# Row sum kept per batch on the vector engine, expert weights in four loads, gated second layers added up in one group

## The chip, the cores and the metric

The kernel runs on one core of a Trainium2 chip. The metric is the device time of one execution in microseconds (us); the number to be predicted is the median over several executions.

## What is computed

Two layers act on x, 3125 rows of 256 features in float32. Each has three blocks: a graph block (sparse neighbour sums over 53125 edges), a linear attention ("mix") block with a feed-forward part, and a block of experts. The change touches mostly the expert block of layer 1, which is the end of the program. There one pair of experts serves all rows:

```
m      = mean over the 3125 rows of xn          # xn: x, normalized without gain and offset
probs  = softmax(m @ Wr + br), capped by a capacity, softmax again
e0, e1, g0, g1 = the two largest and their gates
y_j    = gelu(xn @ W1[e_j] + b1[e_j]) @ W2[e_j] + b2[e_j]      # 256 -> 512 -> 256
x      = x + layernorm(xn + g0*y_0 + g1*y_1) * gamma + beta
```

## The kernel before, in words

Each engine has its own instruction stream, written out by hand and tied to the others by named semaphores; nothing schedules it. Rows stand as 25 tiles of 125 rows (`TP`), which are taken in 5 batches (`NB`) of 5 tiles (`BT`). `X` holds the running rows, `XN` the normalized ones, both in on-chip memory. In layer 0 the experts are chosen row by row: 64 blocks of 128 rows go through a loop that loads one expert's packed weights per block (`in_L0_experts`, rows of 2052 floats: 1024 of the first layer, 1024 of the second, 4 of bias) into `wexp`. Layer 1's experts are packed likewise.

The last graph hop, `hop(4)`, is TensorE work (L829): for each of 25 row tiles 25 products of a 125x125 block with a 125x256 tile. Between its groups the mix block of layer 1 is threaded in (`mixes`, `mix2`; L674 is its transposed projection), batch by batch. VectorE's part of a batch ends with `gnn_norm`, `add_out` and `norm` (L1422), whose last instructions write `XN` (L1034). Then it evacuates the next tile (L1391) and goes on to the next batch's `mix2` (L1101), for which it waits until ScalarE has written `pT` (L489).

When all five batches are normalized, the last layer begins. TensorE adds all 25 tiles up by a product with ones (L956, bank 0). VectorE scales by 1/3125 (L1426), TensorE transposes the result (L960), ScalarE copies it out (L620), and TensorE makes the eight routing logits (L965). VectorE and ScalarE in turn do the two softmaxes. Semaphore `routed` lets the SyncE queue (SP) read the two expert numbers and issue four transfers, for each expert its whole weights (L372) and its `b2` (L373). TensorE, ScalarE and VectorE each wait for all four (`L1_experts_in` at 64) before they do anything else; on TensorE this wait stands ahead of the transposes of batch 0 (L972).

Then for each batch: eight hidden chunks of 128 features (`ff_hidden`, L674; chunks 0 to 3 belong to the first expert) into two alternating PSUM places, ScalarE's Gelu of each (L639), and two second layers (`ff_second`, L986), one for each expert. VectorE adds each with its gate (L1464, L1466), then `b2` (L1468), takes statistics (L1012, L1015), subtracts the mean and multiplies by gamma (L1026), scales and adds beta (L1032), adds to `X` (L1048), and SP stores the batch (L378).

Of the kernel before, what the change touches and what calls it, by code (L numbers as in the profile page):

```python
# [12 lines left out]
N = 3125  # L13
# [27 lines left out]
EXP = 2 * F + 4 * D + 4  # L41
# [29 lines left out]
def program(nc, a, out):  # L71
    with ExitStack() as ctx:
# [94 lines left out]
        b2b = batch["b"][:, 0:BS * D].rearrange("p (s f) -> p s f", s=BS)  # L167
        late = [big[0:TP, at_acc + k * BT * D:at_acc + (k + 1) * BT * D].rearrange("p (s f) -> p s f", s=BT) for k in range(2)]
# [90 lines left out]
        def _(sp):  # L259
# [188 lines left out]
        def _(act):  # L448
# [107 lines left out]
            def block_h(i, s):  # L556
                after(act, "slots_hp", i * BS + (s + 1))
                s %= BS
                for f in range(4):
                    ins = A.activation(hTb[:, s, f, :], bank(2 * s + 1)[:, f * P:(f + 1) * P], ACT.Relu,  # L560
                                       bias=wexp[:, s, EXP - 4 + f:EXP - 3 + f])
                ins.then_inc(S("slots_h"), 1)
# [56 lines left out]
            act.wait_ge(S("mean_tr"), 1)  # L619
            A.activation(aT[:, :, :, :].rearrange("p k s c -> p (k s c)")[:, 0:2 * P], bank(1)[:, 0:2 * P], ACT.Copy).then_inc(S("mean_T"), 1)  # L620
            for k in range(3):
                act.wait_ge(S("route_shift"), k + 1)
                if k < 2:
                    A.activation(route[:, 2, :], route[:, 0, :], ACT.Exp, bias=route[:, 1, 0:1], accum_out=route[:, 3, 0:1]).then_inc(S("route_exp"), 1)
                else:
                    A.activation(route[:, 2, 0:1], route[:, 1, 0:1], ACT.Exp).then_inc(S("route_exp"), 1)
            act.wait_ge(S("L1_experts_in"), 64)
# [8 lines left out]
            for i in range(NB):  # L636
                for c in range(8):
                    act.wait_ge(S("ff_hp"), i * 8 + (c + 1))
                    A.activation(hT[:, c, :, :], pair_at(12 + 8 * (c % 2)), ACT.Gelu,  # L639
                                 bias=wexp[:, c // 4, EXP - 4 + c % 4:EXP - 3 + c % 4]).then_inc(S("ff_h"), 1)  # L640
# [8 lines left out]
        def _(pe):  # L649
# [226 lines left out]
            def block_hidden(i, s):  # L876
# [3 lines left out]
                for f in range(4):  # L880
                    for k in range(2):
                        ins = T.matmul(bank(2 * s + 1)[:, f * P:(f + 1) * P], wexp[:, s, k * F + f * P:k * F + (f + 1) * P],  # L882
# [3 lines left out]
            def block_out(i, s):  # L886
                after(pe, "slots_h", i * BS + (s + 1))
                s %= BS
                for f in range(4):
                    ins = T.matmul(bank(2 * s)[:, 2 * P:4 * P], hTb[:, s, f, :], wexp[:, s, 2 * F + f * D:2 * F + (f + 1) * D],  # L890
# [67 lines left out]
            pe.wait_ge(S("mean"), 1)  # L958
            for k in range(2):
                ins = T.transpose(bank(1)[:, k * P:(k + 1) * P], batch["b"][:, k * P:(k + 1) * P], ident[:, :])  # L960
            ins.then_inc(S("mean_tr"), 1)
            pe.wait_ge(S("mean_T"), 1)
            mT = aT[:, :, :, :].rearrange("p k s c -> p (k s c)")
            for k in range(2):
                ins = T.matmul(bank(2)[:, 0:E1], mT[:, k * P:(k + 1) * P], mats["L1_wr"][:, k, :], start=(k == 0), stop=(k == 1))  # L965
            ins.then_inc(S("route_logits"), 1)
            pe.wait_ge(S("L1_experts_in"), 64)
# [7 lines left out]
            def ff_hidden(i, c):  # L975

                if c >= 2:
                    pe.wait_ge(S("ff_h"), i * 8 + (c - 1))
                project_T(wexp[:, c // 4, 0:2 * F].rearrange("p (k f) -> p k f", k=2), c % 4, aT, 12 + 8 * (c % 2), "ff_hp")

            def ff_second(i, j):
                pe.wait_ge(S("ff_h"), i * 8 + 4 * (j + 1))
                pe.wait_ge(S("ff_used"), i * 2 + (j + 1))
                for s in range(BT):
                    for f in range(4):
                        ins = T.matmul(halves(0)[:, s, :], hT[:, 4 * j + f, s, :], wexp[:, j, 2 * F + f * D:2 * F + (f + 1) * D],  # L986
                                       start=(f == 0), stop=(f == 3))
                ins.then_inc(S("ff_y"), 1)

            ff_transposes(0)  # L990
            for i in range(NB):
                pe.wait_ge(S("ff_aT"), i + 1)
                for c in range(6):
# [11 lines left out]
        def _(dve):  # L1005
# [405 lines left out]
            for i in range(NB):  # L1411
# [10 lines left out]
                norm(4 * NB + i, i, "gnn")  # L1422


            dve.wait_ge(S("mean_sum"), 1)
            V.tensor_scalar(batch["b"][:, 0:D], bank(0)[:, 0:D], 1.0 / N, None, ALU.mult).then_inc(S("mean"), 1)  # L1426
# [31 lines left out]
            dve.wait_ge(S("L1_experts_in"), 64)  # L1458
# [58 lines left out]
```

## Time and profile before

| | us |
|---|---|
| median of 3 runs | 3272.88 |
| the three runs | 3282.3, 3272.88, 3271.48 |
| profiled execution, own time | 3282.2 |
| profiled execution, span | 3280.4 |
| TensorE busy | 2659.9 (81%) |
| VectorE busy | 1053.9 (32%) |
| ScalarE busy | 428.9 (13%) |
| GpSimd busy | 1478.7 (45%) |
| mean granted TensorE clock | 0.902 |

The span is the time from the first to the last instruction. Busy shares are means over stages that differ, so the rows further down read single stages. A matmul in float32 stands in the trace as two instructions, so counts there are twice those of the code.

### The profile page before, as it was taken

Reading aid. Unit: us, or ns where it says so; the run is one execution under the profiler, and the core shown is the slowest. Engines: PE = TensorE matmul, PEld = TensorE weight load, DVE = VectorE, ACT = ScalarE, POOL = GpSimd, SP = SyncE. Lnnn points to the kernel's source line nnn. Section 1 sums busy time; section 2 is a strip of 40 time slices with the busy share of each in tenths; the row PEclk is TensorE's granted clock in tenths of the full one; section 3 lists DMA queues with packets and bytes.
Section 4 is the critical chain, followed back from the end, with each engine's and each line's share of the span. In section 5 each row is a group of like instructions: output and inputs, shape, how many; then the busy total and the mean of one; then the engine's idle time right before and its main releaser. Section 6 shows DMA issues by size and latency. Waiting matters only on the chain.

```text
span 3280.4 us, 32422 instructions
## 1 busy us (share of the span) xinstructions
PE 2659.9 (81%) x12688; PEld 2255.0 (69%) x12688; DVE 1053.9 (32%) x2458; ACT 428.9 (13%) x758; POOL 1478.7 (45%) x1003
## 2 busy tenths in 40 slices
PE   0078968899893999999977888354899899998697
PEld 0067866777773788888867777344788787777475
DVE  3187872422421310001132000434211234544133
ACT  0001011111110000000001333111011112222222
POOL 2376677777777777777604777760000000000000
PEclk9996758999996999999987999666999999999799
DMA  9965653544543576776626999510444433332000
GB/s 366 346 190 165 224 150 36 87 67 60 87 59 44 103 181 151 147 157 145 156 69 205 310 298 296 98 1 12 137 137 131 117 92 98 104 98 65 29 16 24
DMA packets 240280, 431.22 MB, mean 131 GB/s; under 512 B 137073, under 2 KB 164602, under 8 KB 224122
## 3 DMA queue, kind: packets, MB, share of 16 engines
q1 hardware_dynamic: 110458, 370.59, 36.3%
q0 software_dynamic: 129696, 58.87, 14.1%
q8 instruction: 89, 1.46, 0.2%
q14 instruction: 37, 0.30, 0.0%
HBM read 372.32 MB, written 97.03 MB: 143 GB/s over the span
## 4 chain that ended last, share of the span: by engine, by line
PE 49%; POOL 18%; DVE 12%; DMA 9%; issue 7%; another core or an unknown queue 3%; ACT 2%; SPq 1%; DVEq 0%; POOLq 0%; ACTq 0%
PE PS L829 28%; POOL weight_cells L418 18%; PE PS L674 5%; DMA b<-in_L_b 5%; PE PS L662 4%; DMA weight_cells<-wts,addr 3%; PE PS L986 3%; PE PS L882 2%; PE PS L801 2%; PE PS L890 1%; DVE stats_mix L1012 1%; PE PS L682 1%; PE PS L655 1%; DVE X L1048 1%
## 5 line engine op out<-in xcount | busy, mean ns | idle before, releaser
L829 PE MATMUL PS<-big,hid 125*125 125x256 f32 (+1 forms) x5000 | 1093.5, 380 | 5.7 <-DMA hid<-count_cells 4.4
L829 PEld LDWEIGHTS PS<-big,hid 125*125 125x125 f32 x5000 | 935.8, 188 | 150.5 <-issue 4.7
L418 POOL DMA_INDIRECT weight_cells<-wts,addr x416 | 672.2, 1616 | 313.6 <-issue 147.4
L418 POOL DMA_INDIRECT count_cells<-cnt,addr x416 | 661.7, 1591 | 210.8 <-issue 134.6
L801 PE MATMUL PS<-big,hid 125*125 125x256 f32 x1250 | 288.3, 391 | 44.1 <-DMA hid<-weight_cells 43.7
L801 PEld LDWEIGHTS PS<-big,hid 125*125 125x125 f32 x1250 | 241.7, 195 | 82.3 <-issue 44.1
L763 PE MATMUL PS<-hid,big 128*128 128x32 f32 x832 | 148.7, 352 | 183.8 <-DMA cols<-in_L_cols 102.8
L763 PEld LDWEIGHTS PS<-hid,big 128*128 128x128 f32 x832 | 148.4, 279 | 187.2 <-DMA cols<-in_L_cols 103.0
L882 PE MATMUL PS<-hid,big 128*128 128x128 f32 x1024 | 133.8, 286 | 45.5 <-DMA b<-in_L_b 45.1
L882 PEld LDWEIGHTS PS<-hid,big 128*128 128x128 f32 x1024 | 124.6, 199 | 54.8 <-issue 54.4
L431 POOL DMA_INDIRECT hid<-token_rows,token_of x64 | 63.8, 996 | 146.1 <-DVEq L1346 121.4
L655 PE MATMUL PS<-ident,XN 125*128 125x125 f32 x250 | 42.9, 336 | 105.1 <-DVE XN L1034 74.7
L1238 DVE TENSOR_TENSOR big<-big,PS 125x256 f32<-125x256 f32 x100 | 40.5, 418 | 267.8 <-PE PS L801 267.7
L890 PE MATMUL PS<-big,hid 128*128 128x256 f32 x512 | 124.0, 386 | 0.0
L1151 DVE FIND_INDEX8 hid<-key,big 128x8 uint32<-128x2048 f32 x52 | 118.1, 2282 | 0.0
L459 ACT ACTIVATE aT<-PS 128x1250 f32<-128x1250 f32 x45 | 54.5, 1211 | 450.4 <-PE PS L655 450.4
L655 PEld LDWEIGHTS PS<-ident,XN 125*128 125x128 f32 x250 | 38.3, 181 | 108.4 <-DVE XN L1034 76.0
L1048 DVE TENSOR_TENSOR X<-X,big 125x1280 f32<-125x1280 f32 x20 | 29.5, 1490 | 249.5 <-ACT big L544 242.6
L1356 DVE TENSOR_TENSOR hid<-PS,b 128x256 f32<-128x256 f32 x60 | 25.5, 424 | 258.4 <-PE PS L890 258.4
L674 PE MATMUL PS<-aT,w_L_w 128*128 128x500 f32 (+1 forms) x400 | 107.8, 428 | 0.0
L890 PEld LDWEIGHTS PS<-big,hid 128*128 128x128 f32 x512 | 95.0, 196 | 10.8
L454 ACT ACTIVATE std_mix<-mv_mix,eps 125x5 f32<-125x5 f32 x45 | 13.5, 300 | 649.7 <-DVE mv_mix L1015 649.6
(260 smaller groups left out, 2817.8 us busy)
## 6 DMA issues: line engine op xcount, KB each, us to landing
big<-in_L_experts SPq DMA_DIRECT2D x66, 1026.0 KB, 5.9
hid<-weight_cells SPq DMA_DIRECT2D x100, 500.0 KB, 3.6
hid<-count_cells SPq DMA_DIRECT2D x100, 500.0 KB, 3.5
weight_cells<-big POOLq DMA_DIRECT2D x25, 1562.5 KB, 38.7
count_cells<-zero_strip SPq DMA_DIRECT2D x25, 1562.5 KB
hid<-weight_cells SPq DMA_DIRECT2D x125, 312.5 KB, 2.9
hid<-weight_cells SPq DMA_DIRECT2D x50, 562.5 KB, 3.8
hid<-count_cells SPq DMA_DIRECT2D x50, 562.5 KB, 3.7
```

Source lines behind the costliest of these rows:

```text
L418: g.indirect_dma_start(to, bass.IndirectOffsetOnAxis(ap=addr[:, j:j + 1], axis=0), value[:, j:j + 1], None, compute_op=ALU.add).then_inc(S ...
L431: g.indirect_dma_start(xblk(b % BS), None, Xd, bass.IndirectOffsetOnAxis(ap=token_of[:, b:b + 1], axis=0)).then_inc(S(f"block_in{b % BS}") ...
L655: ins = T.transpose(strips[:, k, s, :], src[:, s, k * P:(k + 1) * P], ident[0:TP, 0:TP])
L662: ins = T.matmul(out_(s), aT[:, k, s, :], w[:, k, 0:n], start=(k == 0), stop=(k == 1))
L674: ins = T.matmul(dst, w[:, k, f * P:(f + 1) * P], src[:, k, s:s + n, :], start=(k == 0), stop=(k == 1))
L763: ins = T.matmul(bank(7)[:, 0:2 * WC], hot[k][:, j, :], owc[w % 2][:, k * HALF + j, :], start=(k == 0 and j == 0), stop=(k == 1 and j == H ...
L801: ins = T.matmul(bank(HB0 + (q + 1) % HBN)[0:TP, 0:D], part(q % PSLOT)[0:TP, k * TP:(k + 1) * TP], H[:, gr * BT + k, :], start=(k == 0), s ...
L829: ins = T.matmul(bank(HB0 + q % HBN)[0:TP, 0:n], ring(k % RING, CHW)[0:TP, (d - lo) * TP:(d - lo + 1) * TP], HOP_IN[h][:, d, 0:n], start=( ...
L882: ins = T.matmul(bank(2 * s + 1)[:, f * P:(f + 1) * P], wexp[:, s, k * F + f * P:k * F + (f + 1) * P], xTb[:, s, k, :], start=(k == 0), st ...
L890: ins = T.matmul(bank(2 * s)[:, 2 * P:4 * P], hTb[:, s, f, :], wexp[:, s, 2 * F + f * D:2 * F + (f + 1) * D], start=(f == 0), stop=(f == 3))
L986: ins = T.matmul(halves(0)[:, s, :], hT[:, 4 * j + f, s, :], wexp[:, j, 2 * F + f * D:2 * F + (f + 1) * D], start=(f == 0), stop=(f == 3))
L1151: ins = V.max_index(first_i[:, h * 8:h * 8 + 8].bitcast(U32), kw[:, h * 8:h * 8 + 8], key_row[w % 2])
```

## The change

1. In `hop(4)`, after each batch's norm, VectorE reduces the batch's five tiles of `XN` to one 125x256 sum (`tensor_reduce` over the tile index, whose elements are 1 KB apart), adds it to `x_sum`, and adds beta to the batch's rows of `X`. After the last batch TensorE adds `x_sum` up over partitions with two products whose moving operand is ones, which gives the sum already transposed; one scaling writes `mean_T`. The 25 products, the transposes and ScalarE's copy are gone.
2. The packed expert rows are now bias, first layer, second layer, in both layers of the network. The last layer's weights come in four loads: first layers of both experts, then second layers, then the two `b2`. Each engine waits for the piece it needs. The transposes of batch 0 stand ahead of every such wait.
3. VectorE multiplies the second-layer weights in place by the gates. The two second layers of a batch are one accumulation of eight products per tile (`ff_second(i, s)`), after all eight hidden chunks; the transposes of the next batch stand behind its first tile.
4. `XN + b2` is formed ahead of the second layer's end (`a5`), and the last scaling adds straight to `X`.

```diff
-EXP = 2 * F + 4 * D + 4
+EXP = 4 + 2 * F + 4 * D
+W1_AT, W2_AT = 4, 4 + 2 * F
...
             sp.wait_ge(S("routed"), 1)
+            chosen = []
             for j in range(2):
-                e = sp.value_load(mi5[0:1, 0, j:j + 1].bitcast(I32), min_val=0, max_val=E1 - 1)
-                sp.dma_start(wexp[:, j, :], a["L1_experts"][bass.ds(e, 1), :, :].rearrange("a p f -> (a p) f")).then_inc(S("L1_experts_in"), 16)
-                sp.dma_start(b2x[:, j, :], a["L1_b2"][bass.ds(e, 1), :].rearrange("a f -> (a f)").partition_broadcast(P)).then_inc(S("L1_experts_in"), 16)
+                chosen.append(sp.value_load(mi5[0:1, 0, j:j + 1].bitcast(I32), min_val=0, max_val=E1 - 1))
+                sp.dma_start(wexp[:, j, 0:W2_AT],
+                             a["L1_experts"][bass.ds(chosen[j], 1), :, 0:W2_AT].rearrange("a p f -> (a p) f")).then_inc(S(f"ff_w1_in{j}"), 16)
+            for j in range(2):
+                sp.dma_start(ff_w2[j],
+                             a["L1_experts"][bass.ds(chosen[j], 1), :, W2_AT:EXP].rearrange("a p f -> (a p) f")).then_inc(S(f"ff_w2_in{j}"), 16)
+            for j in range(2):
+                sp.dma_start(b2x[:, j, :], a["L1_b2"][bass.ds(chosen[j], 1), :].rearrange("a f -> (a f)").partition_broadcast(P)).then_inc(S("ff_b2_in"), 16)
...
-            pe.wait_ge(S("normed"), 4 * NB)
-            for t in range(NT):
-                ins = T.matmul(bank(0)[:, 0:D], ones[0:TP, :], XN[:, t, :], start=(t == 0), stop=(t == NT - 1))
+            pe.wait_ge(S("x_sum"), 1)
+            for k in range(2):
+                ins = T.matmul(bank(0)[:, k * P:(k + 1) * P], x_sum[:, k * P:(k + 1) * P], ones[0:TP, :], start=True, stop=True)
             ins.then_inc(S("mean_sum"), 1)
...
-            pe.wait_ge(S("L1_experts_in"), 64)
...
+                if i == 0 and c % 4 == 0:
+                    pe.wait_ge(S(f"ff_w1_in{c // 4}"), 16)
...
+            def ff_second(i, s):
+                for c in range(8):
+                    if s == 0 and c >= 5:
+                        pe.wait_ge(S("ff_h"), i * 8 + (c + 1))
+                    ins = T.matmul(halves(0)[:, s, :], hT[:, c, s, :], ff_w2[c // 4][:, (c % 4) * D:(c % 4 + 1) * D],
+                                   start=(c == 0), stop=(c == 7))
...
+                for c in range(8):
                     ff_hidden(i, c)
-                ff_second(i, 0)
-                ff_hidden(i, 6)
-                ff_hidden(i, 7)
-                if i < NB - 1:
-                    pe.wait_ge(S("ff_h"), i * 8 + 8)
-                    ff_transposes(i + 1)
-                ff_second(i, 1)
+                if i == 0:
+                    pe.wait_ge(S("ff_scaled"), 2)
+                else:
+                    pe.wait_ge(S("ff_used"), i)
+                for s in range(BT):
+                    ff_second(i, s)
+                    if s == 0 and i < NB - 1:
+                        ff_transposes(i + 1)
...
                 norm(4 * NB + i, i, "gnn")
+                dve.wait_ge(S("normed"), 3 * NB + i + 1)
+                if i == 0:
+                    link(V.tensor_reduce(x_sum, tiles(XN, i).rearrange("p s f -> p f s"), AX.X, ALU.add))
+                else:
+                    link(V.tensor_reduce(part_sum, tiles(XN, i).rearrange("p s f -> p f s"), AX.X, ALU.add))
+                    link(V.tensor_tensor(x_sum, x_sum, part_sum, ALU.add))
+                if i == NB - 1:
+                    dve.sem_inc(S("x_sum"), 1)
+                link(V.tensor_tensor(tiles(X, i), tiles(X, i), rowbc("L1_ffn_beta"), ALU.add))
...
-            dve.wait_ge(S("L1_experts_in"), 64)
+            for j in range(2):
+                dve.wait_ge(S(f"ff_w2_in{j}"), 16)
+                V.tensor_scalar(ff_w2[j], ff_w2[j], route[:, 9, j:j + 1], None, ALU.mult).then_inc(S("ff_scaled"), 1)
+            dve.wait_ge(S("ff_b2_in"), 32)
...
             for i in range(NB):
...
+                link(V.tensor_tensor(a5, tiles(XN, i), over(b2x[0:TP, 0, :], BT), ALU.add))
+                dve.wait_ge(S("ff_y"), (i + 1) * BT)
+                V.tensor_tensor(r5, halves(0), a5, ALU.add).then_inc(S("ff_used"), 1)
...
+                for s in range(BT):
+                    t = i * BT + s
+                    ins = V.scalar_tensor_tensor(out=X[:, t, :], in0=b5[:, s, :], scalar=rstd[:, s:s + 1], in1=X[:, t, :], op0=ALU.mult, op1=ALU.add)
+                ins.then_inc(S("L1_ffn_out"), 1)
```

TensorE at the start of the last layer, before: the sum with ones (L956), the transposes of the mean (L960), the logits (L965), then the transposes of batch 0 (L972), which stand behind the wait for the experts. The index ahead of each row is its place in TensorE's program.

```order
592 L956 MATMUL PS<-XN,ones 128x256 x25
593 L960 MATMUL PS<-ident,b 128x128 x2
594 L965 MATMUL PS<-w_L_gate,aT 128x8 x2
595 L972 MATMUL PS<-ident,XN 128x125 x10
596 L674 MATMUL PS<-aT,big 128x4x125 x2
```

The same place now; `big` in the first row is `x_sum`:

```order
592 L964 MATMUL PS<-ones,big 128x128 x2
593 L968 MATMUL PS<-w_L_gate,pT 128x8 x2
594 L974 MATMUL PS<-ident,XN 128x125 x10
595 L682 MATMUL PS<-aT,big 128x4x125 x2
```

The 25 products and the transposes are gone from ahead of the logits, and the wait for weights now stands behind row 594.

TensorE at the end of batch 0, before: second layer of the first expert (L986), the last two hidden chunks, the next batch's transposes, second layer of the other expert.

```order
608 L986 MATMUL PS<-big,hid 125x256 x20
609 L674 MATMUL PS<-aT,big 128x4x125 x2
610 L674 MATMUL PS<-aT,big 128x125 x2
611 L674 MATMUL PS<-aT,big 128x4x125 x2
612 L674 MATMUL PS<-aT,big 128x125 x2
613 L972 MATMUL PS<-ident,XN 128x125 x10
614 L986 MATMUL PS<-big,hid 125x256 x20
```

The same place now:

```order
609 L682 MATMUL PS<-aT,big 128x4x125 x2
610 L682 MATMUL PS<-aT,big 128x125 x2
611 L989 MATMUL PS<-big,hid 125x256 x8
612 L974 MATMUL PS<-ident,XN 128x125 x10
613 L989 MATMUL PS<-big,hid 125x256 x32
```

All hidden chunks come first, and the transposes moved from between the last chunk and a second layer to behind eight products of it; the counts add up to the same.

SP's queue behind the last chunk of the hop, now (before: whole weights of 2052 floats and `b2` of one expert, then of the other):

```order
353 L377 DMA big<-in_L_experts 128x1028
354 L376 TENSOR_LOAD mi
355 L376 ISA x2
356 L377 ISA
357 L377 DMA big<-in_L_experts 128x1028
358 L380 ISA
359 L380 DMA big<-in_L_experts 128x1024
360 L380 ISA
361 L380 DMA big<-in_L_experts 128x1024
362 L383 ISA
363 L383 DMA pT<-in_L_b 128x256
```

The first transfer is half as large as before, and both `b2` moved to the end.

## Rows read from the trace of the kernel before

**Rows 1.** The page: span; shares of the chain that ended last.

```profile
span 3280.4 us, 32422 instructions
PE 49%; POOL 18%; DVE 12%; DMA 9%; issue 7%; another core or an unknown queue 3%; ACT 2%; SPq 1%; DVEq 0%; POOLq 0%; ACTq 0%
```

**Rows 2.** Timeline, last layer's start: start us, duration us, engine, line; idle before.

```profile
3044.70 1.70 DVE L1034 TENSOR_SCALAR XN<-X,mv_gnn,rstd_gnn 125x256 f32<-125x256 f32 x5
3046.45 13.93 PE L956 MATMUL PS<-XN,ones 125*128 125x256 f32 x50 [16.86 <-DVE XN L1034]
3060.43 0.42 DVE L1426 TENSOR_SCALAR b<-PS 128x256 f32<-128x256 f32 x1 [14.03 <-PE PS L956]
...
3061.82 0.61 PE L965 MATMUL PS<-w_L_gate,aT 128*128 128x8 f32 x4 [0.47 <-ACT aT L620]
...
3067.53 0.35 SPq L372 DMA_DIRECT2D big<-in_L_experts  x1
...
3069.18 0.33 SPq L372 DMA_DIRECT2D big<-in_L_experts  x1
...
3076.91 2.35 PE L972 MATMUL PS<-ident,XN 125*128 125x125 f32 x10 [14.47 <-DMA pT<-in_L_b]
...
3080.67 15.84 PE L674 MATMUL PS<-aT,big 128*128 128x500 f32 x48 [1.42 <-ACT aT L632]
```

**Rows 3.** Timeline, last hop, between two batches of VectorE's work.

```profile
2721.30 1.71 DVE L1034 TENSOR_SCALAR XN<-X,mv_gnn,rstd_gnn 125x256 f32<-125x256 f32 x5
2722.19 7.37 PE L674 MATMUL PS<-aT,w_L_wq 128*128 128x500 f32 x16 [4.13 <-ACT aT L459]
...
2730.90 1.52 DVE L1101 TENSOR_SCALAR b<-PS 128x625 f32<-128x625 f32 x2 [7.50 <-ACT pT L489]
...
2803.41 6.04 PE L674 MATMUL PS<-aT,w_L_wq 128*128 128x500 f32 x16 [4.13 <-ACT aT L459]
...
2810.79 1.52 DVE L1101 TENSOR_SCALAR b<-PS 128x625 f32<-128x625 f32 x2 [6.18 <-ACT pT L489]
```

**Rows 4.** Groups by line and shape, VectorE: busy us, mean ns | idle before.

```profile
L1156 DVE TENSOR_REDUCE hid<-hid 128x16 f32<-128x128 f32 x26 | 7.4, 286 | 0.9
L1191 DVE TENSOR_REDUCE big<-big 128x1 f32<-128x416 f32 x4 | 2.3, 586 | 0.1
L1321 DVE TENSOR_REDUCE rdeg<-big 125x25 f32<-125x400 f32 x2 | 1.9, 967 | 0.1
L1459 DVE TENSOR_SCALAR pT<-pT,route 128x256 f32<-128x256 f32 x1 | 0.4, 352 | 9.3 <-DMA pT<-in_L_b 9.3
```

**Rows 5.** Landing: line L372's two loads; from the page, chunk loads.

```profile
DMA to landing us min/median/max: 5.5/6.4/7.3
...
hid<-count_cells SPq DMA_DIRECT2D x100, 500.0 KB, 3.5
```

**Rows 6.** Stretches: length, busy of PE, PEld, DVE, ACT, POOL; granted clock; DMA share; GB/s.

```profile
3077.00:3082.00 5.00, 3.58 (x12) 2.69 (x13) 0.79 (x2) 2.56 (x3) 0.00 (x0) 0.50 0.01 3
3082.00:3087.00 5.00, 5.00 (x11) 2.41 (x11) 0.00 (x0) 0.78 (x1) 0.00 (x0) 0.56 0.00 0
3141.56:3177.97 36.41, 35.54 (x155) 25.78 (x155) 12.59 (x25) 10.29 (x13) 0.00 (x0) 1.00 0.06 18
```

**Rows 7.** The chain in order of time, last batch: start us, us, what.

```profile
3250.78 4.26 PE PS L674 x16
...
3255.06 0.79 ACT hid L639
...
3255.89 8.91 PE PS L986 x40
...
3266.41 1.50 DVE r L1468
```

**Rows 8.** Layer 0's expert loop: line L882's first and last start; a stretch, columns as in rows 6.

```profile
L882 PE MATMUL PS<-hid,big x1024: 275/275/553, 1756.9 to 2056.6; 128*128 128x128 f32 x171
...
1850.00:1900.00 50.00, 43.04 (x289) 38.51 (x288) 4.67 (x11) 16.80 (x55) 39.95 (x34) 1.00 0.97 313
```

More of the change, by code:

```diff
@@ L617, in _ @@
             gnn1(NB - 1)
-            act.wait_ge(S("mean_tr"), 1)
-            A.activation(aT[:, :, :, :].rearrange("p k s c -> p (k s c)")[:, 0:2 * P], bank(1)[:, 0:2 * P], ACT.Copy).then_inc(S("mean_T"), 1)
-            for k in range(3):
+            for k in range(2):
                 act.wait_ge(S("route_shift"), k + 1)
[L623 to L627, printed above, removed]
+                A.activation(route[:, 2, :], route[:, 0, :], ACT.Exp, bias=route[:, 1, 0:1], accum_out=route[:, 3, 0:1]).then_inc(S("route_exp"), 1)
+            act.wait_ge(S("route_shift"), 3)
+            A.activation(route[:, 2, 0:1], route[:, 1, 0:1], ACT.Exp).then_inc(S("route_exp"), 1)
             def ff_transposed(i):
@@ L951, in _ @@
                 pass
-            pe.wait_ge(S("normed"), 4 * NB)
-            for t in range(NT):
-                ins = T.matmul(bank(0)[:, 0:D], ones[0:TP, :], XN[:, t, :], start=(t == 0), stop=(t == NT - 1))
+            pe.wait_ge(S("x_sum"), 1)
+            for k in range(2):
+                ins = T.matmul(bank(0)[:, k * P:(k + 1) * P], x_sum[:, k * P:(k + 1) * P], ones[0:TP, :], start=True, stop=True)
             ins.then_inc(S("mean_sum"), 1)
-            pe.wait_ge(S("mean"), 1)
+            pe.wait_ge(S("mean_T"), 1)
             for k in range(2):
[L960 to L965, printed above, removed]
+                ins = T.matmul(bank(2)[:, 0:E1], mean_T[:, k * P:(k + 1) * P], mats["L1_wr"][:, k, :], start=(k == 0), stop=(k == 1))
             ins.then_inc(S("route_logits"), 1)
-            pe.wait_ge(S("L1_experts_in"), 64)
             def ff_transposes(i):
@@ L975, in ff_hidden @@
             def ff_hidden(i, c):
+                if i == 0 and c % 4 == 0:
+                    pe.wait_ge(S(f"ff_w1_in{c // 4}"), 16)
                 if c >= 2:
                     pe.wait_ge(S("ff_h"), i * 8 + (c - 1))
[L979 to L987, printed above, removed]
+                project_T(wexp[:, c // 4, W1_AT:W2_AT].rearrange("p (k f) -> p k f", k=2), c % 4, aT, 12 + 8 * (c % 2), "ff_hp")
+            def ff_second(i, s):
[4 more added lines that the diff above has]
+                                   start=(c == 0), stop=(c == 7))
                 ins.then_inc(S("ff_y"), 1)
@@ L1422, in _ @@
                 norm(4 * NB + i, i, "gnn")
+                dve.wait_ge(S("normed"), 3 * NB + i + 1)
[7 more added lines that the diff above has]
+                link(V.tensor_tensor(tiles(X, i), tiles(X, i), rowbc("L1_ffn_beta"), ALU.add))
             dve.wait_ge(S("mean_sum"), 1)
[L1426 removed]
+            V.tensor_scalar(mean_T, bank(0)[:, 0:2 * P], 1.0 / N, None, ALU.mult).then_inc(S("mean_T"), 1)
             R = lambda k: route[:, k, :]
@@ L1462, in _ @@
+            _, mv, std, rstd = ln_mem["mix"]
             for i in range(NB):
-                dve.wait_ge(S("ff_y"), i * 2 + 1)
-                V.scalar_tensor_tensor(out=r5, in0=halves(0), scalar=route[0:TP, 9, 0:1], in1=tiles(XN, i), op0=ALU.mult, op1=ALU.add).then_inc(S("ff_used"), 1)
-                dve.wait_ge(S("ff_y"), i * 2 + 2)
-                V.scalar_tensor_tensor(out=r5, in0=halves(0), scalar=route[0:TP, 9, 1:2], in1=r5, op0=ALU.mult, op1=ALU.add).then_inc(S("ff_used"), 1)
-                dve.wait_ge(S("ff_used"), i * 2 + 3)
```

31 lines of the change are left out of this document (19 added, 12 removed).

## The prediction

> **What bounds the kernel now.** I read the page first, then the chain of work that ended last in order of time, then the timeline of the two stages that the diff touches, the last hop and the last layer, and last the groups by shape for prices. The page says that TensorE holds 49% of the chain [rows 1]. That is a mean over 3280.4 us; the change touches about the last 240 us and, between batches, the last hop, so those stages decide.
>
> In the last layer's start the reader is to see one thing at a time on an otherwise empty core: 13.93 us of products with ones, the route through VectorE, TensorE and ScalarE to the logits, the softmaxes until the first expert load is issued at 3067.53, then nothing until the transposes at 3076.91 and the first hidden chunk at 3080.67 [rows 2]. All of it is on the path. From there TensorE is the bound: a steady batch takes 36.41 us, of which it is busy 35.54, at full clock (1.00) [rows 6]. The missing 0.87 us is the wait for the last Gelu: in the last batch L674 ends at 3255.04, the Gelu starts at 3255.06 and L986 at 3255.89, 0.85 us [rows 7]. Behind the last product VectorE alone ends the program.
>
> In the last hop VectorE is on the path up to the norm, but behind it VectorE is idle: after the next tile's evacuation it waits 7.50 us for ScalarE's `pT` at the first batch border, and 6.18 us at the shortest of four [rows 3].
>
> **Part 1, the mean.** Removed from the path: from the end of XN (3046.40) to the scaling at 3060.43 are 14.03 us, and from that scaling to the logits at 3061.82 another 1.39 [rows 2]. Added behind the last batch: one reduce of 1280 elements to 256, one add of 256, one add of 1280 (beta), one scaling.
>
> The reduce has no row of its own. With neighbouring elements, 416 take 0.586 us and 128 take 0.286 [rows 4], so (586-286)/(416-128) = 1.04 ns an element and 0.15 us fixed, which makes 1.49 us for 1280. With elements 100 bytes apart, 400 take 0.967 [rows 4], so (967-153)/400 = 2.03 ns, which makes 2.76 us. The new one steps by 1 KB, so it is nearer the second row: I take 2.76, with 1.49 as the lower bound and, as the upper, twice the strided rate, 5.36. [...]
>
> An add of 256 is put at the 0.42 of the scaling of 256 [rows 2], one of 1280 takes 1.50 [rows 7]. TensorE's two products (four instructions in the trace) run beside the beta add: the four of L965 take 0.61 us at 8 columns [rows 2], those here are 128 columns wide, and ten of 125 took 2.35, so about 0.95, under 1.50. With three gaps of 0.05 the scaling starts 2.76+0.42+1.50+0.15 = 4.8 us after XN instead of 14.03: 9.2 us. The logits then follow the 0.42 us scaling at 0.5 instead of 1.39: 0.9 us. **10.1 us** (8 to 11.4 by the reduce's bounds).
>
> The same instructions at the four earlier batch borders are again 4.8 us (no add of 256 at the first). They lie in the 7.50 to 6.18 us in which VectorE waits for `pT`, and the evacuation that they push back feeds a bank that TensorE wants three tiles later. Price: 0. Without the cover it would be 4.8 at each of four, 19 us. What is queued behind them is L1101, and ScalarE's exponential behind that.
>
> **Part 2, the loads.** Transposes of batch 0, ScalarE's copy and the Gelu table now lie in the wait for weights. The first hidden chunk waits for 514 KB (first layer and bias) instead of 2.3 MB. The nearest row is 3.5 us from issue to landing for 500 KB; a whole expert of 1026 KB took 5.5 at the fastest [rows 5]. I take 3.6: the start moves from 13.14 us behind the first issue (3080.67-3067.53) to 3.6: **9.5 us**. Bounds: 5.5 for a landing no quicker than a whole expert (7.6 us), 3.5 for one like the chunks (9.6). [...]
>
> The second expert's first layer is wanted four chunks later, at least 8.5 us; it is issued 1.65 us behind as now [rows 2], so it is hidden. The second layers are wanted after eight chunks, 20 us (15.84 plus 4.26 for the last two [rows 2, 7]). They land by about 9.4 us behind the first issue, as all loads do now (3076.91), and are scaled in two steps of 1024 elements; 256 took 0.352 [rows 4], so at most 1.4 each. That is about 12.2 us behind the issue, needed at 3.6+20.1 = 23.7: hidden by 11 us.
>
> The clock: the hidden chunks begin at the half level (0.50 from 3077 to 3082, 0.56 to 3087 [rows 6]), because TensorE was idle before them. Six chunks take 15.84 us against 3x4.26 = 12.8 at full level [rows 2, 7]: 3.1 us lost. After the change TensorE is idle there too, so I keep 3.1. Bounds from rows: in the last hop sixteen such instructions took 7.37 and, at another border, 6.04 after an idle stretch [rows 3], 3.1 and 1.8 over the 4.26 at full level; if the half level holds as long from the first chunk as now from the transposes (half up to 3087-0.12x5 = 3086.4 by [rows 6], so 9.5 us), the loss is 4.75. The term is +1.6 to -1.3.
>
> **Part 3, one group.** The products are as many and as wide. The transposes no longer wait for the Gelu, since behind the eight chunks come ten instructions for which five Gelus suffice, 2.2 us at 8.91/40 each [rows 7]; the last Gelu is done about 0.85 us after its chunk. So 0.86 us a batch goes, five times: **4.3 us**. The batch should take 35.55.
>
> **Part 4, the tail.** L1468 (1.50 us) and the last L1048, the same add of 1280 elements, leave the end of the program [rows 7], and the first addition costs 1.49 to 1.56 as before: **3.1 us** with two gaps. `a5` and the beta add lie under TensorE.
>
> **Layer 0's loop** keeps its bytes; its weights start 16 bytes further in each row. I price this at 0: DMA is at 0.97 there [rows 8] and rows of 8208 bytes move as before.
>
> **Sum.** 10.1+9.5+4.3+3.1 = 27.0 us. The profiled execution has span 3280.4 and own time 3282.2, so 3253.4 and 3255.2. That execution is near the upper of the three runs; the median is 3272.88, so the forecast is 3272.9-27.0 = **3246 us**. Ten us (0.3%) is about what a measurement of this kernel can tell from no change.
>
> **The rivals.**
> - *The pieces land together.* If the engines share their time between queued loads, the first piece is there only when the weights are all there, about 8.5 us behind the issue. Part 2 is then 4.6 instead of 9.5: 3251. For it speaks that a load takes longer behind others: 7.3 us for the second expert, 5.5 for the first [rows 5]. Against it, the same rows: the first (issued at 3067.53) landed at 3073.0 and the second (3069.18 [rows 2]) at 3076.5, so the first was not held until both were there. [...]
> - *VectorE's added work comes out from under the wait.* The turning point is a border's work above 6.18 us, a reduce above 4.1. At the upper bound of 5.36 a border's work is 7.4: about 1.5 us over the waits in all, and 2.6 more behind the last batch: 3250.
> - *Half clock for longer* (1.6 us): 3248. For it speaks that TensorE now idles from the last hop to the first chunk with only some 3.5 us of work between; against it, that it idled 14.47 us before the transposes already [rows 2]. [...]
> - *No measurable change*: the runs fall on the upper level that the profile and one of three show, about 3282-27 = 3255, or a second thing is lost as well: 3262.
> - *Slower.* The 16-byte shift slows TensorE's reads of expert weights. In layer 0's loop TensorE is busy 43.04 of 50 us [rows 8], so a slow-down shows only beyond 16% there. To be slower by 10 us overall it has to give back 37 us over 303 us of loop (1756.9 to about 2060, 64 blocks of 16 instructions), which is 12% of it and, on top of the 16%, reads about 30% slower: 3283. No row speaks for it; against it, the shift is the same kind of start that slots further along had before, and the rows of L882 have one median, 275 ns, over all slots.
>
> **Chances.** The forecast 0.64 (its own range 3240 to 3250), pieces together 0.10, VectorE uncovered 0.05, longer half clock 0.08, upper level or another loss 0.10 (half of these still over 0.3% faster), slower 0.03. Range 3238 to 3258: from 27 us plus the cheap reduce and a few us between measurements, up to the upper level. Faster by over 0.3% 0.93, within it 0.04, slower 0.03.
>
> **What would show it.** Right: products with ones gone; scaling about 4.8 us behind XN; first hidden chunk about 3.6 us behind the first load; batches 35.55 us apart; last product to last VectorE instruction 8.3 us instead of 11.3; the waits for `pT` in the last hop down to some 1.4 to 2.7 us with its spacing of batches unchanged. Wrong: L1101 without a wait; a wait of TensorE for the scaled weights; a longer block period in layer 0's loop.

## The result, and the profile after

| | before | after |
|---|---|---|
| median, us | 3272.18 (4 runs) | 3241.02 (4 runs) |
| lowest to highest | 3270.04 to 3282.3 | 3239.75 to 3248.41 |
| profiled execution, span | 3280.4 | 3238.6 |

The ratio is 0.991, 95% interval 0.9882 to 0.9939: 0.9% faster. The forecast was 3246 in a range of 3238 to 3258.

The page of the changed kernel, its span and the busy time of its engines:

```profile
span 3238.6 us, 32340 instructions
PE 2654.4 (82%) x12640; PEld 2253.9 (70%) x12640; DVE 1060.6 (33%) x2464; ACT 428.5 (13%) x757; POOL 1476.4 (46%) x1003
```

The page shows almost nothing: VectorE is busy 7 us longer, TensorE 5 us less. The two spans are 41.8 us apart, which is more than the medians are. So each trace is cut at its last write of XN, behind which the last layer begins. A view of that line gives shortest/median/longest ns, and the start of its first and last instruction (before, then after):

```profile
L1034 DVE TENSOR_SCALAR XN<-X,mv_gnn,rstd_gnn x25: 405/408/416, 2721.3 to 3046.0; 125x256 f32<-125x256 f32 x25
```

```profile
L1038 DVE TENSOR_SCALAR XN<-X,mv_gnn,rstd_gnn x25: 405/408/414, 2705.4 to 3030.0; 125x256 f32<-125x256 f32 x25
```

Of the 41.8 us, 16.0 lie ahead of that point (3046.0 against 3030.0) and 25.8 behind it (234.4 against 208.6). From the first to the last of these instructions both take 324.6 to 324.7 us: the last hop is as long as before. The 16.0 us are already there at 2721.3 against 2705.4, and most of them at the end of the weight scatter on GpSimd, whose last instruction starts at 1021.8 and 1007.9. The diff doesn't touch it. The control below says what they are.

The last layer's start in the timeline after; it answers to [rows 2]:

```profile
3028.68 1.70 DVE L1038 TENSOR_SCALAR XN<-X,mv_gnn,rstd_gnn 125x256 f32<-125x256 f32 x5
3030.42 2.31 DVE L1431 TENSOR_REDUCE big<-XN 125x256 f32<-125x1280 f32 x1
3032.77 0.43 DVE L1432 TENSOR_TENSOR big<-big 125x256 f32<-125x256 f32 x1
3033.31 1.22 PE L964 MATMUL PS<-ones,big 125*128 125x128 f32 x4 [19.72 <-DVEq L1434]
3033.34 1.49 DVE L1435 TENSOR_TENSOR X<-X,row_store 125x1280 f32<-125x1280 f32 x1
3034.87 0.42 DVE L1439 TENSOR_SCALAR pT<-PS 128x256 f32<-128x256 f32 x1
3035.35 1.02 PE L968 MATMUL PS<-w_L_gate,pT 128*128 128x8 f32 x4 [0.82 <-DVE pT L1439]
3036.22 2.33 PE L974 MATMUL PS<-ident,XN 125*128 125x125 f32 x10
...
3041.45 1.46 SPq L377 DMA_DIRECT2D big<-in_L_experts  x2
...
3045.33 19.74 PE L682 MATMUL PS<-aT,big 128*128 128x500 f32 x64 [6.78 <-DMA big<-in_L_experts]
```

The scaling starts 4.49 us behind XN instead of 14.03; the two products lie under the beta add; the first load is issued 11.07 us behind XN instead of 21.13, and the first chunk starts 3.88 us behind that instead of 13.14. The transposes are done long before.

The first load has landed 3.7 us behind its issue. The views of the two lines that load weights (first layers, then second layers) say:

```profile
L377 SPq DMA_DIRECT2D big<-in_L_experts x2: 348/350/352, 3041.4 to 3042.6; - x2
DMA to landing us min/median/max: 3.7/4.6/5.5
...
L380 SPq DMA_DIRECT2D big<-in_L_experts x2: 333/333/333, 3043.1 to 3043.6; - x2
DMA to landing us min/median/max: 6.3/7.1/8.0
```

The second layers are there 8.0 to 10.2 us behind the first issue, so the first piece was not held until all weights were there.

A steady batch in the chain of the changed kernel, in order of time; it answers to [rows 7]:

```profile
3083.40 8.50 PE PS L682 x32
...
3091.93 0.78 ACT hid L647
...
3092.73 1.28 ACT L464
...
3094.34 1.28 ACT L647
...
3095.64 0.79 ACT hid L647
...
3096.47 4.51 PE PS L682 x16
3100.98 3.46 PE PS L989 x16
3104.44 1.07 PE PS L974 x10
3105.51 13.81 PE PS L989 x64
3119.32 1.78 PE PS L682 x5
```

The batch takes 35.92 us (3083.40 to 3119.32), and there is a new wait in it. Behind the fourth Gelu ScalarE loads the table of the square root (L464), takes the square root of the batch before, and loads Gelu's table again (L647); the two rows of 1.28 us are these loads. The fifth Gelu ends at 3096.43, and only then TensorE may write chunk 6. At the end, 12.53 us lie between the last product (3226.07) and the end of the span, 15.60 before; the last VectorE instruction ends 8.2 us behind the last product, 11.3 before.

### The profile page after: what moved, and what is told of

Same layout as the page of the kernel before. It is cut to its first block, busy times and chain, and to the rows that moved or that the text cites. A ratio compares the mean times of both kernels' runs of the same rounds, so it can differ in the third digit from the quotient of the medians.

```text
span 3238.6 us, 32340 instructions
## 1 busy us (share of the span) xinstructions
PE 2654.4 (82%) x12640; PEld 2253.9 (70%) x12640; DVE 1060.6 (33%) x2464; ACT 428.5 (13%) x757; POOL 1476.4 (46%) x1003
## 4 chain that ended last, share of the span: by engine, by line
PE 53%; DVE 14%; POOL 13%; DMA 7%; issue 5%; another core or an unknown queue 3%; ACT 2%; SPq 1%; DVEq 0%; POOLq 0%; ACTq 0%
PE PS L837 28%; POOL weight_cells L428 13%; PE PS L670 6%; PE PS L682 4%; DMA b<-in_L_b 4%; PE PS L989 3%; PE PS L890 2%; DMA weight_cells<-wts,addr 2%; PE PS L771 2%; PE PS L898 2%; PE PS L809 2%; DVE stats_mix L1016 1%; PE PS L663 1%; PE PS L690 1%
## 5 line engine op out<-in xcount | busy, mean ns | idle before, releaser
L771 PEld LDWEIGHTS PS<-hid,big 128*128 128x128 f32 x832 | 153.8, 287 | 185.1 <-DMA cols<-in_L_cols 102.8
L890 PEld LDWEIGHTS PS<-hid,big 128*128 128x128 f32 x1024 | 129.7, 205 | 44.5 <-issue 44.4
L682 PE MATMUL PS<-aT,w_L_w 128*128 128x500 f32 (+1 forms) x400 | 107.8, 428 | 0.0
L464 ACT ACTIVATE std_mix<-mv_mix,eps 125x5 f32<-125x5 f32 x45 | 13.5, 300 | 656.2 <-DVE mv_mix L1019 656.2
```

Of the source, the lines that this page charges most:

```text
L682: ins = T.matmul(dst, w[:, k, f * P:(f + 1) * P], src[:, k, s:s + n, :], start=(k == 0), stop=(k == 1))
L771: ins = T.matmul(bank(7)[:, 0:2 * WC], hot[k][:, j, :], owc[w % 2][:, k * HALF + j, :], start=(k == 0 and j == 0), stop=(k == 1 and j == H ...
```

## The experiments

The kernels below were run in three sets, each with runs of before beside them: before again, packing only, mean only and layer 0 packed as before with 29 (median 3267.8 us, from 3259.6 to 3274.5); whole experts, the two kernels with a later square root and two more reduces with 17 (3268.9, from 3262.9 to 3274.9); early transposes and one more reduce with 13 (3269.1, from 3262.7 to 3276.4). The changed kernel itself was not run again beside them: its 0.991 (0.9882 to 0.9939) is from the comparison above. Its nearest relative in the first set is the changed kernel with layer 0 packed as before. A few microseconds cannot be told from one such median, so each trace is also read in two stretches: the last hop from the first to the last write of XN, and from the last write to the end of the span.

| kernel | ratio to before (95%) | last hop | last XN to end |
|---|---|---|---|
| before, again | 0.9995 (0.9984 to 1.0006) | 324.6 | 234.4 |
| packing only | 0.9998 (0.9986 to 1.0011) | 324.6 | 234.5 |
| mean only | 0.9968 (0.9955 to 0.9982) | 324.7 | 224.1 |
| early transposes only | 0.9982 (0.9968 to 0.9997) | 324.7 | 230.9 |
| changed, layer 0 packed as before | 0.9908 (0.9891 to 0.9924) | 324.6 | 208.7 |
| changed, whole experts | 0.9922 (0.9907 to 0.9937) | 324.7 | 209.6 |
| changed, square root later | 0.9909 (0.9896 to 0.9923) | 324.6 | 206.2 |
| changed, adds and square root later | 0.9908 (0.9894 to 0.9922) | 324.7 | 205.5 |
| changed, one more reduce | 0.9907 (0.9889 to 0.9925) | 324.8 | 209.2 |
| changed, two more reduces | 0.9989 (0.9980 to 0.9998) | 352.1 | 208.8 |

**The kernel before, again.** No edit.

> The kernel before, unchanged, as a second trace of it. Its first trace was 16.0 us later than the changed kernel at the last write of XN, of which the end of the weight scatter on GpSimd holds 13.9 (1021.8 against 1007.9) and the loop over layer 0's blocks 5.5 (299.7 against 294.2 us from the first to the last L882). If the scatter's pace is chance of an execution and the loop is the change's doing: scatter near 1008 to 1012, loop again 299 to 300, time 3270 to 3273. If both are chance: loop anywhere between 294 and 300 at a time of 3270 to 3273. Ratio to the kernel before 1.000 either way.

The scatter on GpSimd in this trace (L418, weights; first and last start):

```profile
L418 POOL DMA_INDIRECT weight_cells<-wts,addr x416: 1545/1551/2798, 118.0 to 1007.8; - x139
```

The same kernel's first trace, same line:

```profile
L418 POOL DMA_INDIRECT weight_cells<-wts,addr x416: 1544/1550/2772, 118.1 to 1021.8; - x139
```

The same kernel ends this scatter 14.0 us earlier in one execution than in the other, and its last write of XN comes at 3031.3 instead of 3046.0. So 14.7 of the 16.0 us belong to the execution and not to the change. Layer 0's loop took 298.1 us (1743.3 to 2041.4); what it takes in other kernels decides the rest.

**Packing only.** In the kernel before:

```diff
-EXP = 2 * F + 4 * D + 4
+EXP = 4 + 2 * F + 4 * D
+W1_AT, W2_AT = 4, 4 + 2 * F
...
-                                       bias=wexp[:, s, EXP - 4 + f:EXP - 3 + f])
+                                       bias=wexp[:, s, f:f + 1])
...
-                        ins = T.matmul(bank(2 * s + 1)[:, f * P:(f + 1) * P], wexp[:, s, k * F + f * P:k * F + (f + 1) * P],
+                        ins = T.matmul(bank(2 * s + 1)[:, f * P:(f + 1) * P], wexp[:, s, W1_AT + k * F + f * P:W1_AT + k * F + (f + 1) * P],
```

> The kernel before with the expert rows packed bias, first layer, second layer, and nothing else. The forecast put this at 0: ratio 1.000. The rival is that it accounts for the 5 us by which the measured gain (31.2) passes what the last layer's trace shows (25.8): then 3267, ratio 0.9984, with the loop over layer 0's blocks near 294 us instead of 299.7. Second rival, named ahead of the result: the 16-byte shift slows reads, ratio above 1.

Its loop over layer 0's blocks took 294.0 us:

```profile
L883 PE MATMUL PS<-hid,big x1024: 274/275/552, 1739.1 to 2033.1; 128*128 128x128 f32 x171
```

That looks like the rival, but mean only, with the old packing, took 294.8 (1742.2 to 2037.0), and the ratio is 0.9998. Over all twelve traces the loop takes 294.8 to 299.8 us with the old packing and 294.0 to 302.1 with the new one: neither gain nor loss.

**Mean only.** The kernel before with part 1 (row sums per batch, two products, scaling to `mean_T`), without the beta add:

```diff
-            pe.wait_ge(S("normed"), 4 * NB)
-            for t in range(NT):
-                ins = T.matmul(bank(0)[:, 0:D], ones[0:TP, :], XN[:, t, :], start=(t == 0), stop=(t == NT - 1))
+            pe.wait_ge(S("x_sum"), 1)
+            for k in range(2):
+                ins = T.matmul(bank(0)[:, k * P:(k + 1) * P], x_sum[:, k * P:(k + 1) * P], ones[0:TP, :], start=True, stop=True)
```

> The kernel before with the sum over rows kept on VectorE and the two products behind it, without the beta add. If VectorE's work at the batch borders is hidden (forecast): scaling of the mean about 2.3+0.4+1.3+0.2 = 4.2 us behind XN instead of 14.0, so about 10.7 us shorter, ratio 0.9967, and batches of the last hop as far apart as before. If it surfaces at the borders: up to 2.9 us at each of four, the gain down to nothing, and L1101's relative shows no wait.

10.3 us shorter behind XN, 10.7 expected, and the last hop unchanged. The interval of the ratio holds the 0.9967 that was expected.

**The changed kernel with layer 0 packed as before.**

```diff
+        if g == "L0":
+            a["L0_experts"] = np.concatenate([a["L0_experts"][:, :, 4:], a["L0_experts"][:, :, 0:4]], axis=2)
```

> The changed kernel with layer 0's expert rows packed as before (bias last) and layer 1's as changed. If the packing is worth 5 us in layer 0's loop: 3246, ratio 0.9920, loop near 299.7. If it is worth nothing: 3241, ratio 0.9905, loop like the changed kernel's 294.2 or anywhere between.

0.9908 against the changed kernel's 0.991, 208.7 us against 208.6, and a loop of 296.5 us. The 5 us by which the first comparison of medians (31.2) passes the 25.8 of the traces have no cause in the packing. They are within the noise: the interval of the first comparison, 0.9882 to 0.9939, is 20 to 39 us, and that of this kernel, 0.9891 to 0.9924, is 25 to 36.

**Early transposes only.** In the kernel before:

```diff
             ins.then_inc(S("route_logits"), 1)
-            pe.wait_ge(S("L1_experts_in"), 64)
...
+            pe.wait_ge(S("L1_experts_in"), 64)
             for i in range(NB):
                 pe.wait_ge(S("ff_aT"), i + 1)
```

and the same move on ScalarE.

> The kernel before with nothing but the transposes of batch 0 and ScalarE's copy of them put ahead of the wait for the experts. Theory: the first hidden chunk follows the last landing directly, 9.4 us behind the first issue instead of 13.1, so 3.7 us less; from the last XN to the end 230.7 instead of 234.4, ratio 0.9989. Rival: the transposes served to bring TensorE's clock up, so the chunks lose up to 1.6 us more at half clock and the gain is 2.1.

3.5 us less behind XN; the interval of the ratio, 0.9968 to 0.9997, holds the 0.9989 that was expected. The first chunk starts 9.40 us behind the first issue:

```profile
3071.63 0.35 SPq L372 DMA_DIRECT2D big<-in_L_experts  x1
...
3081.03 15.99 PE L674 MATMUL PS<-aT,big 128*128 128x500 f32 x48 [13.39 <-DMA pT<-in_L_b]
```

Six chunks took 15.99 us against 15.84 before, 0.15 more and not 1.6, so the rival is out.

**Whole experts.** In the changed kernel:

```diff
-                sp.dma_start(wexp[:, j, 0:W2_AT],
+                sp.dma_start(wexp[:, j, :],
...
-                sp.dma_start(ff_w2[j],
...
-                dve.wait_ge(S(f"ff_w2_in{j}"), 16)
+                dve.wait_ge(S(f"ff_w1_in{j}"), 16)
```

> The changed kernel with each expert's weights in one load (two weight loads and the two b2 in place of four and two); transposes and copies still ahead of the wait. Theory: of the 9.3 us between the first issue and the first hidden chunk that the change saved, 3.7 are the transposes and copy that stand ahead of the wait now, and about 3.7 the wait for one expert instead of both with b2 (landing 5.5 instead of 9.3), so only 1.8 to 1.9 are the split itself: first chunk 5.6 us behind the first issue instead of 3.9. Rival: what counts is the size of the first piece, then most of the 9.3 is lost and the first chunk starts 9 us or later. From the last XN to the end 210 us by the theory, 213 or more by the rival.

```profile
3043.99 1.46 SPq L377 DMA_DIRECT2D big<-in_L_experts  x2
...
3049.48 19.06 PE L679 MATMUL PS<-aT,big 128*128 128x500 f32 x64 [8.40 <-DMA big<-in_L_experts]
```

The first chunk starts 5.49 us behind the issue, 1.6 later than with the split, and the eight chunks behind it take 19.06 instead of 19.74, so 1.0 us is left of it; the clock was back at full level 3.0 us behind the start of the first chunk, 4.6 in the changed kernel. Of the 9.26 us, 3.7 are the transposes, about 3.9 a wait for the first expert alone in place of one for both and their `b2`, and 1.6 the split within an expert. The first expert landed 5.4 us behind its issue, with the second still on its way (7.2 us behind its own), so the rival of pieces that land together is out.

**Square root behind chunk 7.** In the changed kernel:

```diff
-                    if c == 3 and i:
+                    if c == 7 and i:
                         ln_std("ff", i - 1, "mix")
```

> The changed kernel with ScalarE's square root of the batch before moved from behind the fourth Gelu to behind the eighth. Theory: with all eight hidden chunks in a row, the two table loads around the square root (1.28 us each) push the fifth Gelu back and TensorE waits 0.37 us a batch (batches 35.92 us apart, TensorE's work 35.55); moved, batches are 35.55 apart, 1.5 us over four, and from the last XN to the end 206.7 instead of 208.2. Rival: the 0.37 is another gap (a slot of hidden chunks that waits for PSUM): batches stay at 35.92. Time: at most 1.5 us under the changed kernel, ratio about 0.990.

Its chain, a batch:

```profile
3095.57 16.98 PE PS L682 x64
3112.55 3.46 PE PS L989 x16
3116.01 1.07 PE PS L974 x10
```

The batch is unbroken: 16.98+3.46+1.07+13.82 = 35.33 us. That is 0.59 less than 35.92, more than the 0.37 that I expected. The wait itself was 0.33 (idle time of TensorE before the sixteen instructions of L682), those sixteen took 4.51 instead of 4.24, and the 35.55 that I took for TensorE's bare work still held transposes of 1.29, which are 1.07 here, where they follow products directly. Four batches give 2.4 us, and that is what the stretch shows: 208.6 to 206.2.

**Two more reduces at the borders, and one more.** In the changed kernel (with `range(1)` for the second):

```diff
+                if i < NB - 1:
+                    for _ in range(2):
+                        link(V.tensor_reduce(part_sum, tiles(XN, i).rearrange("p s f -> p f s"), AX.X, ALU.add))
```

> The changed kernel with two more reduces (2.35 us each, results unused) at the four batch borders of the last hop, none behind the last batch. The waits for pT there were 3.42, 1.66, 2.66 and 3.19 us in the changed kernel's trace. Theory (VectorE's border work is free up to these waits and then fully on the path): 4.7 us more at each border cost 1.3+3.0+2.0+1.5 = 7.9 us, and no wait for pT is left. Rival (the hop's products can be done meanwhile, so TensorE's total sets the end): under 2 us. Second rival (border work was never hidden): 18.8 us. The time itself: 7.9 more is ratio 0.9930 against 0.9905.

The cost was 27.5 us in the last hop, more than any of the three expected. Stretches of its first border (columns as in [rows 6]), and below the place behind the same border in the changed kernel:

```profile
2718.00:2724.00 6.00, 4.73 (x29) 3.94 (x27) 3.38 (x4) 3.02 (x3) 0.00 (x0) 1.00 0.30 85
2724.00:2738.00 14.00, 14.00 (x59) 12.50 (x58) 0.39 (x1) 0.00 (x0) 0.00 (x0) 0.63 0.16 41
```

```profile
2720.00:2730.00 10.00, 10.00 (x65) 9.22 (x65) 0.81 (x3) 0.00 (x0) 0.00 (x0) 1.00 0.23 71
```

TensorE was idle for 1.27 us in the first stretch, waiting for VectorE, and behind it the granted clock is 0.63, a mean of stretches at the half level (0.50 from 2725 to 2733) and at full level, against 1.00 in the changed kernel. At the four borders TensorE waits 1.27, 2.97, 3.02 and 1.76 us for `pT` of VectorE (L1109), 9.0 us in all:

```profile
2722.76 0.48 PE L736 MATMUL PS<-kvbd,pT 128*125 128x128 f32 x2 [1.27 <-DVE pT L1109]
...
2810.69 0.79 PE L736 MATMUL PS<-kvbd,pT 128*125 128x128 f32 x2 [2.97 <-DVE pT L1109]
...
2899.89 0.48 PE L736 MATMUL PS<-kvbd,pT 128*125 128x128 f32 x2 [3.02 <-DVE pT L1109]
...
2986.10 0.48 PE L736 MATMUL PS<-kvbd,pT 128*125 128x128 f32 x2 [1.76 <-DVE pT L1109]
```

The borders are 6.3, 9.3, 5.4 and 6.5 us further apart than in the changed kernel. So about 9 of the 27.5 us are waits, near the 7.9 of uncovered work, and 18.5, or 4.6 a border, go with the half clock behind them: the stretches behind the other three have clocks of 0.50, 0.80 and 0.62. The whole last hop bears this out, first the changed kernel, then this one:

```profile
2705.40:3030.00 324.60, 294.07 (x1388) 242.36 (x1388) 176.98 (x404) 67.30 (x73) 0.00 (x0) 0.94 0.29 86
```

```profile
2707.60:3059.70 352.10, 312.83 (x1388) 259.08 (x1388) 195.55 (x412) 67.30 (x73) 0.00 (x0) 0.89 0.27 79
```

The same 1388 instructions of TensorE take 18.8 us longer, at a mean clock of 0.89 instead of 0.94, and TensorE is idle for 8.7 us more (39.3 against 30.5). The one more reduce was run to see where this begins:

> The changed kernel with one more reduce (2.35 us, result unused) at each of the four borders of the last hop. The run with two more cost 27.5 us in the last hop where the waits used up account for 7.9; its trace shows TensorE at 0.63 of its clock for the 14 us behind the first border. Theory: uncovered work costs itself and, once TensorE has idled there, the half clock behind it, some 5 us a border. Then one more reduce, which passes only the second border's wait of 1.66 us (by 0.7) and uses up most of the others (3.42, 2.66, 3.19), costs 0.7 in the last hop if so short an idle time leaves the clock up, and about 5 if it does not. Rival (each added reduce costs its share of the 27.5, whatever the waits): 13.7 us. First to last write of XN: 324.6 in the changed kernel, so 325.3, about 330, or 338.

It cost 0.2 us. VectorE's waits for `pT` are 1.09 us, none, none, and 0.69; the first two:

```profile
2717.55 1.52 DVE L1105 TENSOR_SCALAR b<-PS 128x625 f32<-128x625 f32 x2 [1.09 <-ACT pT L499]
2798.07 1.51 DVE L1105 TENSOR_SCALAR b<-PS 128x625 f32<-128x625 f32 x2
```

At the second border TensorE waits 0.70 us for `pT` (0.55 at the third), and the 10 us behind it have a clock of 1.00:

```profile
2802.41 0.48 PE L736 MATMUL PS<-kvbd,pT 128*125 128x128 f32 x2 [0.70 <-DVE pT L1109]
...
2802.00:2812.00 10.00, 9.59 (x64) 8.95 (x65) 0.36 (x1) 0.16 (x1) 0.00 (x0) 1.00 0.27 89
```

Up to here the added work is all but free (0.2 us in the last hop, 0.8 with what lies behind it); the second added reduce costs 27.3 us more.

**Adds, later square root, last beta add behind the routing.** In the changed kernel, besides the edit above:

```diff
-                    link(V.tensor_reduce(part_sum, tiles(XN, i).rearrange("p s f -> p f s"), AX.X, ALU.add))
-                    link(V.tensor_tensor(x_sum, x_sum, part_sum, ALU.add))
+                link(V.tensor_tensor(q2, XN[:, i * BT:i * BT + 2, :], XN[:, i * BT + 2:i * BT + 4, :], ALU.add))
+                    V.tensor_tensor(part_sum, XN[:, i * BT + 4, :], x_sum, ALU.add)
+                    link(V.tensor_tensor(q2[:, 0, :], q2[:, 0, :], q2[:, 1, :], ALU.add))
+                    link(V.tensor_tensor(x_sum, q2[:, 0, :], part_sum, ALU.add))
```

> The changed kernel with the square root behind the eighth Gelu, the strided reduce replaced by adds of neighbouring elements (512, 256, 256, 256), and the last batch's beta add moved behind the routing. Theory: adds 0.69+0.43+0.43+0.43 and gaps, 2.2 us against 2.8; the scaling no longer behind a 1.5 us add but behind two products of 1.22, 0.2 less; batches 35.55 apart, 1.5 less. Together 2.3 us, from the last XN to the end 205.9 instead of 208.2. Rival: adds between tiles cost as much as the reduce, since the loss was per instruction and not per stride: 206.6.

```profile
3033.91 0.69 DVE L1429 TENSOR_TENSOR b<-XN 125x512 f32<-125x512 f32 x1
...
3035.44 0.42 DVE L1436 TENSOR_TENSOR big<-b,big 125x256 f32<-125x256 f32 x1
...
3037.23 0.42 DVE L1444 TENSOR_SCALAR pT<-PS 128x256 f32<-128x256 f32 x1 [1.37 <-PE PS L964]
```

The sum is there 1.95 us behind its first add (3033.91 to 3035.86) instead of 2.78 (3030.42 to 3033.20). So adds of neighbours are cheaper than the reduce, and the rival is out. The stretch to the end is 205.5 us, the shortest of all, 3.1 under the changed kernel: 2.4 of them are the later square root, as above, and 0.7 the adds and the moved beta add together. The median, 3238.15, and the ratio, 0.9908, don't tell the two apart: 3 us are under what runs of this kernel show.

## Why the prediction was right, and the steps that missed

The measured median, 3241.02, lies 5 us under the forecast and inside its own range of 3240 to 3250. The four terms were right in kind and in order of size; inside them several steps missed, and some of the misses offset each other.

**The mean: 10.1 forecast, 10.06 in the trace** (21.13 to 11.07 from XN to the first issue). That the two agree so closely is luck. The scaling came 9.54 us earlier, not 9.2, because the reduce took 2.31 us, not 2.76: between the 1.04 ns an element of neighbours and the 2.03 of the small strided one. From the scaling to the logits 0.91 went, as forecast. The other way, the logits took 1.02 us where the forecast had 0.6, which cost 0.4: that price was from a row at full level. Before, 13.93 us of products stood ahead of the logits; now TensorE comes from 19.72 us of idle time and two short products, and the granted clock is 0.50 (columns as in [rows 6]; before, then after):

```profile
3061.80:3062.50 0.70, 0.61 (x4) 0.52 (x4) 0.03 (x1) 0.70 (x1) 0.00 (x0) 1.00 0.00 0
```

```profile
3035.00:3036.40 1.40, 1.05 (x5) 1.05 (x6) 0.29 (x1) 0.00 (x0) 0.00 (x0) 0.50 0.02 6
```

Within the 13.93 us that went the clock had also come up: it was 0.50 from 3046 to 3050 and 1.00 at the logits. Mean only, without these products, has the same 1.02 us for the logits at 0.50. The two products with ones took 1.22 us instead of 0.95, but they lie under the beta add and cost nothing.

**The borders: free, as forecast.** The waits shrank from 7.50 and 6.18 to 3.42 and 1.66 us, and the last hop stayed at 324.6. The forecast had 1.4 to 2.7 us left; the shorter reduce leaves more. The price that I gave for lost cover was mis-sized, however: 4.8 us a border for the work alone. Where cover ran out, each border cost 6.9 on average (27.5/4), of which only 2.0 was uncovered work; the clock was the larger part. The forecast had put the clock under the start of the last layer only; in the trace with two more reduces its mean over the last hop is 0.89 against 0.94.

**The loads: 9.5 forecast, 9.26 measured.** The first piece landed in 3.7 us against 3.6 taken, and the chunk started 0.14 later. The clock term, put at no change, gave 0.36 us: eight chunks took 19.74 against 20.1. The clock rose from the half level to full 4.6 us behind the start of the first chunk, 5.8 us before the change; worked out from the shares of these two stretches, before, then after:

```profile
3086.00:3087.00 1.00, 1.00 (x4) 0.39 (x3) 0.00 (x0) 0.04 (x1) 0.00 (x0) 0.78 0.00 0
```

```profile
3049.00:3050.00 1.00, 1.00 (x5) 0.98 (x5) 0.53 (x1) 0.07 (x1) 0.00 (x0) 0.52 0.95 353
```

One step here was wrong: "Gelu table now lie in the wait for weights". The table was loaded only when the first chunk was done:

```profile
3049.93 1.28 ACT L647 ACT_TABLE_LOAD   x1 [7.77 <-PE PS L682]
```

The cost is small, as the second chunk covers the load: TensorE's next weight load waits 0.16 us for ScalarE.

**One group: 4.3 forecast, 3.4 measured** (from the first chunk to the last product 184.13 before, 180.74 after). This is the step that failed: "So 0.86 us a batch goes". The first batch is 1.45 us shorter (39.52 to 38.07), of which 0.36 is the clock's, but each of the four others only 0.49. The step looked at the wait that was to go and not at what the moved second layer had covered. Before, twenty products (8.64 us) stood between chunks 5 and 6, and ScalarE's square root with its two table loads went on under them. Now it stands in the way of the fifth Gelu and costs 0.59 us a batch. That it isn't worse has a second reason that was not foreseen: the transposes, which now follow products directly, take 1.07 us instead of 1.29. So a steady batch loses 0.86+0.22 and gets 0.59 back, 36.41 to 35.92. The run with the later square root shows the wait gone, batches of 35.33 and 2.4 us won back.

**The tail: 3.1 forecast, 3.07 measured.**

**The sum: 27.0 forecast, 25.8 in the traces, 31.2 in the medians.** The difference between the last two is not shown to be the change's. The last write of XN comes at 3046.0 and 3031.3 in two executions of the kernel before, and over the eleven traces whose last hop keeps its length it comes between 3022.8 and 3050.1, in no order that goes with the edits: the kernels with a part of the change lie at 3022.8, 3026.9 and 3050.1, the changed kernel at 3030.0. What makes the last instruction of the weight scatter on GpSimd start at 1003.8 in one execution and 1022.5 in another is open; nothing was tried on it.

## What to carry to other kernels

When a block of work is moved out from between two others, list what other engines did under it; a wait can go on one side and come back on the other (here 0.86 us a batch went and 0.59 came back). Work added to VectorE where it waits cost 0.2 us here as long as it all but fitted the waits (one more reduce of 2.34 us at each of four borders), and beyond them more than itself (27.5 us for 9 us of TensorE's waits), so measure how far away the edge is by adding dummy work. When TensorE work is taken away, ask at which clock the work behind it will run (the logits: 0.61 us at 1.00 before, 1.02 at 0.50 after). With run-to-run scatter several times the expected change, compare stretches of traces between fixed points and not only medians.

## What the runs showed of the hardware that was not expected

- TensorE's granted clock fell to half behind an idle time of 1.27 us that followed a longer one shortly before (4.1 us at the same border, behind which the clock had been at 0.50 and come back to 1.00), and stayed up at another border where that later idle time was 0.70 us. Whether its length alone or the time between the two decides was not tried.
- Four logit instructions of TensorE took 0.61 us at full level (1.00) and 1.02 us at the half level (0.50).
- A reduce over elements 1 KB apart took 2.31 to 2.34 us for 1280 elements, 1.7 ns each; a reduce of 400 elements 100 bytes apart 2.0 ns each.
- A multiply of 1024 neighbouring elements by a per-row value took 0.75 us, half of the 1.4 that four times the 0.352 of 256 elements had given as the bound.
- ScalarE's table load before the first Gelu began at the start of the chunk in one kernel and at its end in another. In the kernel before, where the first Gelu waits for its chunk alone, its table is loaded at 3080.64, as the chunk begins (3080.67). With early transposes it waits for the weights and the chunk, and the load begins at 3085.67, 4.6 us behind the chunk's start at 3081.03. That the Gelu's waits hold up the load in front of it is my reading of these traces; it was not tried by itself.
